# The end of attention in an eight-core transformer layer: output projection tile by tile, the last head's V products apart, one square taken from PSUM, one scaling ahead of a copy

## The chip, the cores and the metric

The kernel runs on all 8 cores of one Trainium2 chip. Each core takes one of the 8 sequences (512 rows of 256) through the whole layer, with weights of its own copy; the cores exchange nothing. The metric is the device time in microseconds of the slowest core.

## The reference, cut to what matters

```python
# attention, 16 heads of 32 (two halves of 16), causal, one sequence of n = 512 rows
Q, K, V = proj(Wq), proj(Wk), proj(Wv)             # each (b, 16, n, 32)
A1 = where(causal, Q1 @ K1.T * scaling, -inf)
A2 = where(causal, Q2 @ K2.T * scaling, -inf)
attn = softmax(A1) - lam * softmax(A2)
O = attn @ V
rms = sqrt(mean(O * O, axis=-1) + EPS)             # over the 32 values of one head
O = O / rms * rms_scale * (1.0 - LAMBDA_INIT)
x = layernorm(x + concat_heads(O) @ Wo.T)
# then a soft mixture of 8 experts: logits, dispatch softmax, slots, two weight layers, combine
x = layernorm(x + ffn(x))
```

## The kernel before, in words

Each engine runs its own fixed program, and semaphores tie them together. The attention part is written as one list, `ORDER`, of steps (kind, a, b). Every engine walks through the whole list and issues only what is its own of each step, so that the list sets the order on TensorE, VectorE (DVE), ScalarE (ACT) and GpSimd (POOL) at once. The last piece of the list is written out by hand in `attention_order()`, and that piece is what the change touches. In it `a, b = 14, 15` are the last two heads and `p, q = 2, 3` the last two groups of four heads. N = 512 rows are four tiles of 128 (`qt` 0 to 3).

The steps of that stretch:

- `T`/`TE` (head, unit 0 to 2): TensorE transposes a head's probabilities, 8, 8 and 4 blocks of 128x128 (L532), and ACT, or DVE for unit 1 of the last head, copies them to `attn_t` in SBUF (L755, L974). Two PSUM banks alternate, so a `T` waits for the copy two units back.
- `CR`, `CW`, `CD` (head): DVE makes the weights of the second softmax and scales it by them (L978, L983, L989), POOL does two of the four tiles (L847). `T` of unit 0 waits for both.
- `PW` and `PV` (group): `attn_t` times V, summed over the keys in bank 7 (`o_bank`, L553). Each of the group's four heads has 32 partitions of the bank, `o_bank[32k:32k+32]`, and the key blocks follow each other in `PV_ORDER` = 0, 1, 3, 2, each for the four heads in turn.
- `OC`: DVE copies the bank to `o_sb` (L993). `OS`: ACT squares `o_sb` into `o_sq` (L761). `MS`: TensorE averages the squares over each head (L565). `MR`: DVE adds epsilon (L998), POOL takes the power -0.5 (group 2) or ACT the root (group 3, L768; step `SQ`, L765, loads its table early). `RW`: DVE spreads the factors over 512 columns (L1007, L1012). `RT`: TensorE transposes them (L572). `RX`: DVE multiplies `o_sb` by them into `on` (L1017).
- `WR` (tile): the residual x is put in a tile's own bank by a product with the identity (L580). `WO` (group, pair of tiles): `on` of a group times `w_o`, added to that bank (L588). A tile is complete when all four groups are in; then `wo_ready` goes up.

After the list, DVE takes the four tiles in order: `bn_stats` (L1034) waits for the tile's `wo_ready`, then mean and variance (L1043), a bound (L1037) and the centred, scaled row `xn` (L1039); POOL takes the power -0.5 of the variance (L882); ACT (tiles 0, 1, L773) and DVE (tiles 2, 3, L1047) multiply by it. TensorE transposes `xn` (L600), ACT copies it out (L776), and TensorE starts the logits of the experts (L616 to L621). The dispatch products (L645) come after the eight logits.

Of the kernel before, what the change touches and what calls it, by code (L numbers as in the profile page):

```python
# [26 lines left out]
NB, N, D = 8, 512, 256  # L27
# [3 lines left out]
P = 128  # L31
# [59 lines left out]
def attention_order():  # L91
# [13 lines left out]
    for n, (_, h, u) in enumerate(scores):  # L105
# [7 lines left out]
        ("WR", 0, 0), ("WR", 1, 0), ("CR", b, 0), ("T", a, 0), ("CW", b, 0), ("T", a, 1), ("OC", p, 0), ("TE", a, 0),  # L113
        ("CD", b, 0), ("TE", a, 1), ("T", a, 2), ("TE", a, 2), ("OS", p, 0), ("WR", 2, 0), ("T", b, 0), ("MS", p, 0),
        ("MR", p, 0), ("T", b, 1), ("TE", b, 0), ("TE", b, 1), ("T", b, 2), ("PW", q, 0), ("PV", q, 0), ("TE", b, 2),
        ("SQ", 0, 0), ("PV", q, 1), ("PV", q, 3), ("PV", q, 2), ("WR", 3, 0), ("WO", 0, 0), ("OC", q, 0), ("OS", q, 0),
        ("RW", p, 0), ("MS", q, 0), ("RT", p, 0), ("MR", q, 0), ("WO", 0, 1), ("RX", p, 0), ("RW", q, 0), ("RT", q, 0),
        ("WO", 1, 0), ("WO", 1, 1), ("RX", q, 0), ("WO", p, 0), ("WO", p, 1), ("WO", q, 0), ("WO", q, 1)]
# [9 lines left out]
for step in ("MS", "RT"):  # L128
    MISC_BANK[MISC.index((step, HG - 1, 0))] = BANKS[1]
# [9 lines left out]
def layer(nc, t, out):  # L139
    ctx = ExitStack()  # L140
    with ctx:
# [165 lines left out]
        def t_seq(h, u):  # L307
            return NTU * h + u
# [27 lines left out]
        def trans_read(n):  # L336

            return trans_free[n % 2], n // 2 + 1
# [61 lines left out]
        with nc.Block() as block:  # L400
# [62 lines left out]
            def _(pe):  # L463
                mm = nc.tensor.matmul

                for kind, a, b in ORDER:
# [70 lines left out]
                    elif kind in ("PW", "PV"):  # L537
# [19 lines left out]
                        if b == PV_ORDER[-1]:  # L557
                            last.then_inc(o_ready, 1)
                    elif kind == "MS":
# [8 lines left out]
                    elif kind == "RT":  # L568

                        pe.wait_ge(wide_ready, a + 1)  # L570
                        for qt in range(NT):
# [9 lines left out]
                    elif kind == "WO":  # L581
# [5 lines left out]
                        for qt in range(2 * b, 2 * b + 2):  # L587
                            last = mm(psum[:, qt, 0:D], on[:, a, P * qt:P * qt + P], w_o[:, a, :],  # L588
                                      start=False, stop=a == HG - 1)
                            if a == HG - 1:  # L590
                                last.then_inc(wo_ready, 1)
# [122 lines left out]
            def _(act):  # L714
# [4 lines left out]
                for kind, a, b in ORDER:  # L719
# [37 lines left out]
                    elif kind == "OS":  # L757
                        act.wait_ge(o_copied, a + 1)
                        if a >= 2:
                            act.wait_ge(misc_ready, misc("MS", a - 2, 0) + 1)  # L760
                        ac(o_sq[a % 2][:], o_sb[a % 2][:], ACT.Square).then_inc(o_squared, 1)  # L761
# [146 lines left out]
            def _(dve):  # L908
# [9 lines left out]
                for kind, a, b in ORDER:  # L918
# [72 lines left out]
                    elif kind == "OC":  # L991
                        dve.wait_ge(o_ready, a + 1)
                        v.tensor_copy(o_sb[a % 2][:], o_bank).then_inc(o_copied, 1)  # L993
# [191 lines left out]
```

## Time and profile before

| | |
|---|---|
| median of 3 runs | 261.59 us (261.56 to 262.17) |
| the profiled execution | 260.48 us, slowest core 258.7 us from first to last instruction |
| spans of its cores | 256.3 to 258.7 us, slowest core 5 |
| busy shares, core 5 | PE 86%, PE weight loads 70%, DVE 77%, ACT 61%, POOL 29% |
| mean granted TensorE clock, core 5 | 0.962 of full |

The profile is of one execution and of its slowest core where no other core is named. Times in its rows count from the first instruction; durations in rows overlap at their ends, since matmuls are pipelined and the end of one is drawn over the start of the next. So the pace of a run of matmuls is read from start to start, not from a duration. An fp32 product is shown as two matmul records, a transpose as one.

### The profile page before, as it was taken

What the parts mean: (1) busy time and instruction counts of PE and PEld (TensorE: products, weight loads), DVE (VectorE), ACT (ScalarE), POOL (GpSimd) and SP (SyncE); (2) the same over time, 40 slices, a digit from 0 to 9 for tenths busy, and PEclk for the clock granted to TensorE, in tenths of its full rate; (3) what the DMA queues carried; (4) which work ended last, traced back from release to release, by engine and by line L of the source; (5) the groups of instructions that cost most, each with busy time, mean ns of one, the idle gap of its engine ahead of it and who ended that gap; (6) DMA issues with size and microseconds to landing.
All of it is one profiled execution on the core that took longest, in us unless ns stands there. A gap on an engine that the chain in (4) does not pass through costs nothing.

```text
span 258.7 us, 4390 instructions; the slowest of 8 cores (256.3 to 258.7 us)
## 1 busy us (share of the span) xinstructions
PE 222.5 (86%) x1560; PEld 182.3 (70%) x1560; DVE 198.0 (77%) x410; ACT 157.9 (61%) x446; POOL 74.7 (29%) x97
## 2 busy tenths in 40 slices
PE   0696666999879999899999959998997999999990
PEld 0572343876657777787797727777897999899990
DVE  2061657687899999999863385894899999999955
ACT  1010467687889998898874044884666499795100
POOL 5009001011212446543824072000000039094004
PEclk9999796899999999999999986999999999999997
DMA  6978859995972830000079920000049498000002
GB/s 125 330 219 182 154 182 179 276 399 210 186 164 71 180 59 4 0 4 0 4 267 285 342 82 1 0 3 0 0 168 315 181 337 302 3 0 0 3 0 82
DMA packets 10966, 34.27 MB, mean 132 GB/s; under 512 B 1600, under 2 KB 2624, under 8 KB 8640
## 3 DMA queue, kind: packets, MB, share of 16 engines
q1 hardware_dynamic: 10080, 31.17, 41.6%
q10 hardware_dynamic: 864, 2.82, 3.8%
q8 instruction: 12, 0.20, 0.3%
q14 instruction: 10, 0.08, 0.1%
HBM read 29.26 MB, written 4.72 MB: 131 GB/s over the span
## 4 chain that ended last, share of the span: by engine, by line
DVE 37%; PE 37%; DMA 15%; ACT 5%; issue 4%; POOL 2%; SPq 0%; POOLq 0%; DVEq 0%; ACTq 0%
DMA qk_scr<-stage 9%; DVE neg_max L968 7%; PE psum L532 6%; DVE w_lo L1094 5%; PE psum L480 4%; PE psum L507 3%; DMA w_qk<-in_w_qk 3%; DVE h_hi L1086 3%; DVE max_run L1098 3%; DVE prob L989 3%; DMA k_stack<-qk_scr 3%; PE psum L553 3%; DVE h_lo L1087 3%; DVE logits L1117 2%; PE psum L588 2%
## 5 line engine op out<-in xcount | busy, mean ns | idle before, releaser
L747 ACT ACTIVATE prob<-psum,neg_max 128x512 f32<-128x512 f32 (+3 forms) x128 | 65.8, 538 | 9.9 <-DVE neg_max L968 9.4
L507 PE MATMUL psum<-k_stack,q_stack 128*128 128x512 f32 (+3 forms) x128 | 40.8, 387 | 8.3 <-ACT prob L747 7.0
L968 DVE TENSOR_REDUCE neg_max<-psum 128x1 f32<-128x384 f32 (+1 forms) x96 | 43.3, 498 | 5.9 <-PE psum L517 5.0
L532 PE MATMUL psum<-ident,prob 128*128 128x128 f32 x320 | 42.6, 274 | 0.8 <-POOL prob L847 0.8
L532 PEld LDWEIGHTS psum<-ident,prob 128*128 128x128 f32 x320 | 35.9, 142 | 1.8 <-issue 1.0
L507 PEld LDWEIGHTS psum<-k_stack,q_stack 128*128 128x128 f32 x128 | 21.9, 197 | 19.9 <-ACT prob L747 14.0
L847 POOL TENSOR_TENSOR prob<-prob,weight 128x128 f32<-128x128 f32 (+1 forms) x32 | 15.8, 514 | 67.1 <-DVE weight L983 66.8
L663 PE MATMUL psum<-slots_t,w 128*128 128x128 f32 x256 | 30.0, 275 | 0.9 <-ACT slots_t L791 0.9
L663 PEld LDWEIGHTS psum<-slots_t,w 128*128 128x128 f32 x256 | 29.3, 192 | 1.2 <-issue 1.1
L480 PE MATMUL psum<-x_t,w_qk 128*128 128x256 f32 x64 | 20.9, 456 | 8.5 <-DMA w_qk<-in_w_qk 8.5
L747 ACT ACTIVATION_READ_ACCUMULATOR prob<-psum,neg_max 128x1 f32 x128 | 27.6, 216 | 0.0
L819 ACT ACTIVATE w_hi<-w 128x1024 fp32r<-128x1024 f32 x16 | 16.1, 1059 | 9.6 <-PE psum L676 7.4
L1094 DVE TENSOR_TENSOR w_lo<-w,w_hi 128x1024 fp32r<-128x1024 f32 x16 | 21.4, 1379 | 0.3 <-ACT w_hi L819 0.3
L517 PE MATMUL psum<-mask_b,ident_b 128*128 128x256 bf16 (+1 forms) x80 | 21.4, 268 | 0.0
L801 ACT ACTIVATE h_sb<-psum,b_sb 128x128 f32<-128x128 f32 x64 | 17.9, 374 | 5.5 <-PE psum L663 5.5
L480 PEld LDWEIGHTS psum<-x_t,w_qk 128*128 128x128 f32 x64 | 13.5, 235 | 10.0 <-DMA w_qk<-in_w_qk 8.5
L755 ACT ACTIVATE attn_t<-psum 128x512 f32<-128x512 f32 (+1 forms) x33 | 16.6, 507 | 5.2 <-PE psum L532 5.2
L674 PE MATMUL psum<-w_hi,h_hi 128*128 128x256 f32 x64 | 18.7, 293 | 0.7 <-DVE h_lo L1087 0.6
L989 DVE TENSOR_SCALAR prob<-prob,weight 128x512 f32<-128x512 f32 (+1 forms) x32 | 18.9, 629 | 0.0
L675 PE MATMUL psum<-w_lo,h_hi 128*128 128x256 f32 x64 | 18.1, 283 | 0.0
L676 PE MATMUL psum<-w_hi,h_lo 128*128 128x256 f32 x64 | 18.1, 282 | 0.0
L730 ACT ACTIVATE stage<-psum 128x512 fp32r<-128x512 f32 x8 | 4.8, 595 | 21.3 <-DMA qk_scr<-stage 11.3
(139 smaller groups left out, 456.3 us busy)
## 6 DMA issues: line engine op xcount, KB each, us to landing
w<-in_w SPq DMA_DIRECT2D x16, 1024.0 KB, 9.4
qk_scr<-stage SPq DMA_DIRECT2D x16, 256.0 KB
q_stack<-qk_scr SPq DMA_DIRECT2D x8, 256.0 KB, 5.2
k_stack<-qk_scr SPq DMA_DIRECT2D x8, 256.0 KB, 6.2
slot_raw<-in_slot ACTq DMA_DIRECT2D x1, 1024.0 KB, 12.6
q_stack<-qk_scr SPq DMA_DIRECT2D x8, 128.0 KB, 5.3
k_stack<-qk_scr SPq DMA_DIRECT2D x8, 128.0 KB, 7.0
b_sb<-in_b SPq DMA_DIRECT2D x1, 1024.0 KB, 9.4
```

Of the source, the lines that this page charges most:

```text
L480: last = mm(misc_bank(n)[:, cols], w_qk[:, a, b, c, :], x_t[:, c, cols], start=c == 0, stop=c == DC - 1)
L507: mm(s_bank(n)[:, col:col + KEYS[qt]], q_stack[hg % 2][:, branch, a % GH, P * qt:P * qt + P], k_stack[hg % 2][:, a % GH, 0:KEYS[qt]], star ...
L517: mm(out, ident_b[:], mask_b[:, 0:blocks, :], start=False, stop=True, skip_group_check=True)\
L532: last = mm(t_bank(n)[:, col + P * (qt - j):col + P * (qt - j) + P], prob[a % P_SLOTS][:, branch, P_COL[qt] + P * j:P_COL[qt] + P * j + P] ...
L663: last = mm(h_bank(n)[:, S * q:S * q + S], w1_sb[k][:, c, P * hc:P * hc + P], slots_t[:, c, S * e:S * e + S], start=c == 0, stop=c == DC - 1)
L674: mm(eo_bank(e), hi, w2_hi[e % 2][:, hc, :], start=hc == 0, stop=False)
L675: mm(eo_bank(e), hi, w2_lo[k][:, hc, :], start=False, stop=False)
L676: last = mm(eo_bank(e), lo, w2_hi[e % 2][:, hc, :], start=False, stop=hc == HC - 1)
L747: last = ac(prob[a % P_SLOTS][:, branch, P_COL[qt]:P_COL[qt] + KEYS[qt]], s_bank(n)[:, col:col + KEYS[qt]], ACT.Exp, scale=-1.0, bias=neg_ ...
L968: last = v.tensor_reduce(neg_max[:, a, branch, qt:qt + 1], s_bank(n)[:, col:col + KEYS[qt]], AX.X, ALU.min)
L989: last = v.tensor_scalar(p2, p2, weight2[:, a, qt:qt + 1], None, ALU.mult)
L1094: v.tensor_tensor(w2_lo[e % W_SLOTS][:, 4 * k:4 * k + 4, :], w2, w2_hi[e % 2][:, 4 * k:4 * k + 4, :].bitcast(F32), ALU.subtract).then_inc( ...
```

## The change

The hand-written tail of `ORDER` is rewritten, and four pieces of work in it change their form.

- `PW`/`PV` of the last group become `PA` (heads 12, 13 and 14, all key blocks, ahead of the last transposes of head 15) and `PB` (head 15 alone, all key blocks, after them).
- `OS` of the last group reads `o_bank` in PSUM rather than `o_sb`, and its `OC` now waits for that square. So the square comes ahead of the copy.
- `CD` of head 15 stands ahead of `OC` of group 2 on DVE.
- `WO` takes one tile at a time. Group 0's four products lie between the steps of the normalisation; those of groups 1 to 3 follow at the end tile by tile, and no longer group by group.
- `RT` of group 2 takes bank 7 and waits for the copy of that bank; `MS` and `RT` of group 3 take bank 6.

```diff
     return order + [
-        ("WR", 0, 0), ("WR", 1, 0), ("CR", b, 0), ("T", a, 0), ("CW", b, 0), ("T", a, 1), ("OC", p, 0), ("TE", a, 0),
-        ("CD", b, 0), ("TE", a, 1), ("T", a, 2), ("TE", a, 2), ("OS", p, 0), ("WR", 2, 0), ("T", b, 0), ("MS", p, 0),
-        ("MR", p, 0), ("T", b, 1), ("TE", b, 0), ("TE", b, 1), ("T", b, 2), ("PW", q, 0), ("PV", q, 0), ("TE", b, 2),
-        ("SQ", 0, 0), ("PV", q, 1), ("PV", q, 3), ("PV", q, 2), ("WR", 3, 0), ("WO", 0, 0), ("OC", q, 0), ("OS", q, 0),
-        ("RW", p, 0), ("MS", q, 0), ("RT", p, 0), ("MR", q, 0), ("WO", 0, 1), ("RX", p, 0), ("RW", q, 0), ("RT", q, 0),
-        ("WO", 1, 0), ("WO", 1, 1), ("RX", q, 0), ("WO", p, 0), ("WO", p, 1), ("WO", q, 0), ("WO", q, 1)]
+        ("WR", 0, 0), ("WR", 1, 0), ("CR", b, 0), ("T", a, 0), ("CW", b, 0), ("T", a, 1), ("CD", b, 0), ("TE", a, 0),
+        ("TE", a, 1), ("T", a, 2), ("TE", a, 2), ("WR", 2, 0), ("OC", p, 0), ("T", b, 0), ("OS", p, 0), ("T", b, 1),
+        ("TE", b, 0), ("MS", p, 0), ("PA", q, 0), ("MR", p, 0), ("T", b, 2), ("TE", b, 1), ("TE", b, 2), ("SQ", 0, 0),
+        ("PB", q, 0), ("WR", 3, 0), ("OS", q, 0), ("OC", q, 0), ("WO", 0, 0), ("MS", q, 0), ("RW", p, 0), ("WO", 0, 1),
+        ("RT", p, 0), ("MR", q, 0), ("WO", 0, 2), ("RX", p, 0), ("WO", 0, 3), ("RW", q, 0), ("RT", q, 0), ("RX", q, 0)] + [
+        ("WO", hg, qt) for qt in range(NT) for hg in range(1, HG)]
...
-for step in ("MS", "RT"):
-    MISC_BANK[MISC.index((step, HG - 1, 0))] = BANKS[1]
+MISC_BANK[MISC.index(("RT", HG - 2, 0))] = BANKS[1]
...
+                    elif kind in ("PA", "PB"):
+
+                        last_read = t_seq(GH * a + GH - (2 if kind == "PA" else 1), NTU - 1)
+                        for k in range(2):
+                            pe.wait_ge(*trans_read(last_read - k))
+                        if kind == "PA":
+                            pe.wait_ge(o_copied, a)
+                        for j in PV_ORDER:
+                            cut = N // 2 if j == PV_ORDER[0] else P * j
+                            for begin, end in ((0, cut), (cut, N))[j != PV_ORDER[0]:]:
+                                for k in range(GH - 1) if kind == "PA" else (GH - 1,):
+                                    h = GH * a + k
+                                    last = mm(o_bank[DV * k:DV * k + DV, begin:end], v_sb[:, j, DV * h:DV * h + DV],
+                                              attn_t[h % AT_SLOTS][:, T_COL[j] + begin - P * j:T_COL[j] + end - P * j],
+                                              start=begin == 0, stop=j == PV_ORDER[-1], skip_group_check=True)
+                        if kind == "PB":
+                            last.then_inc(o_ready, 1)
...
+                        if a == HG - 2:
+                            pe.wait_ge(o_copied, HG)
...
-                        for qt in range(2 * b, 2 * b + 2):
-                            last = mm(psum[:, qt, 0:D], on[:, a, P * qt:P * qt + P], w_o[:, a, :],
-                                      start=False, stop=a == HG - 1)
-                            if a == HG - 1:
-                                last.then_inc(wo_ready, 1)
+                        last = mm(psum[:, b, 0:D], on[:, a, P * b:P * b + P], w_o[:, a, :],
+                                  start=False, stop=a == HG - 1)
+                        if a == HG - 1:
+                            last.then_inc(wo_ready, 1)
...
-                        act.wait_ge(o_copied, a + 1)
+                        if a == HG - 1:
+                            act.wait_ge(o_ready, a + 1)
+                        else:
+                            act.wait_ge(o_copied, a + 1)
...
-                        ac(o_sq[a % 2][:], o_sb[a % 2][:], ACT.Square).then_inc(o_squared, 1)
+                        ac(o_sq[a % 2][:], o_bank if a == HG - 1 else o_sb[a % 2][:], ACT.Square).then_inc(o_squared, 1)
...
                         dve.wait_ge(o_ready, a + 1)
+                        if a == HG - 1:
+                            dve.wait_ge(o_squared, a + 1)
                         v.tensor_copy(o_sb[a % 2][:], o_bank).then_inc(o_copied, 1)
```

On TensorE, the products with V of the last group before, from the transposes of head 15 in units 1 and 2 on (`prob_97` is head 15, `attn_t_104` to `attn_t_107` are heads 12 to 15):

```order
L532 MATMUL psum<-ident,prob_97 128x128 [waits trans_free0]
L532 MATMUL psum<-ident,prob_97 128x128 x7
L532 MATMUL psum<-ident,prob_97 128x128 [waits trans_free1]
L532 MATMUL psum<-ident,prob_97 128x128 x3
L553 MATMUL psum<-attn_t_104,v_sb 32x256 [waits o_copied,trans_free0,trans_free1]
L553 MATMUL psum<-attn_t_105,v_sb 32x256
L553 MATMUL psum<-attn_t_106,v_sb 32x256
L553 MATMUL psum<-attn_t_107,v_sb 32x256
L553 MATMUL psum<-attn_t_104,v_sb 32x256 [waits trans_free0,trans_free1]
L553 MATMUL psum<-attn_t_105,v_sb 32x256
L553 MATMUL psum<-attn_t_106,v_sb 32x256
L553 MATMUL psum<-attn_t_107,v_sb 32x256
```

And in the change, from the last key block of `PA` on, through `PB`, to the first product with `w_o` (L570 is the line of both blocks):

```order
L570 MATMUL psum<-attn_t_104,v_sb 32x256
L570 MATMUL psum<-attn_t_105,v_sb 32x256
L570 MATMUL psum<-attn_t_106,v_sb 32x256
L531 MATMUL psum<-ident,prob_97 128x128 [waits trans_free1]
L531 MATMUL psum<-ident,prob_97 128x128 x3
L570 MATMUL psum<-attn_t_107,v_sb 32x256 [waits trans_free0,trans_free1]
L570 MATMUL psum<-attn_t_107,v_sb 32x256
L570 MATMUL psum<-attn_t_107,v_sb 32x384
L570 MATMUL psum<-attn_t_107,v_sb 32x128
L570 MATMUL psum<-attn_t_107,v_sb 32x256
L598 MATMUL psum<-x_res,ident 128x256 [waits late_in,exp_done]
L605 MATMUL psum<-w_o,on 128x256 [waits misc_free6,wo_scaled]
```

What moved: the four heads' products stood next to each other for each key block, and only behind all transposes; now three heads' products stand ahead of the last four transposes, and the fourth head's five products stand alone behind them, with the waits for the copies of both last units ahead of the first.

On TensorE, the end of the output projection before, the twelve products behind the factors' transposes of group 3:

```order
L588 MATMUL psum<-w_o,on 128x256 [waits misc_free6]
L588 MATMUL psum<-w_o,on 128x256
L588 MATMUL psum<-w_o,on 128x256 [waits misc_free6]
L588 MATMUL psum<-w_o,on 128x256
L588 MATMUL psum<-w_o,on 128x256 [waits misc_free6]
L588 MATMUL psum<-w_o,on 128x256
L588 MATMUL psum<-w_o,on 128x256 [waits misc_free6]
L588 MATMUL psum<-w_o,on 128x256
L588 MATMUL psum<-w_o,on 128x256 [waits misc_free7]
L588 MATMUL psum<-w_o,on 128x256
L588 MATMUL psum<-w_o,on 128x256 [waits misc_free7]
L588 MATMUL psum<-w_o,on 128x256
```

And in the change, the same twelve:

```order
L605 MATMUL psum<-w_o,on 128x256 [waits misc_free6]
L605 MATMUL psum<-w_o,on 128x256 [waits misc_free7]
L605 MATMUL psum<-w_o,on 128x256 [waits misc_free6] x2
L605 MATMUL psum<-w_o,on 128x256 [waits misc_free7]
L605 MATMUL psum<-w_o,on 128x256 [waits misc_free6] x2
L605 MATMUL psum<-w_o,on 128x256 [waits misc_free7]
L605 MATMUL psum<-w_o,on 128x256 [waits misc_free6] x2
L605 MATMUL psum<-w_o,on 128x256 [waits misc_free7]
L605 MATMUL psum<-w_o,on 128x256 [waits misc_free6]
```

What moved: the last group's product of the first tile (the row that waits for `misc_free7` before, `RX` of group 3) stood ninth of the twelve and stands third now. The bank of a wait has changed with the banks (`RX` of group 3 frees bank 6 now, `RX` of group 2 bank 7).

On VectorE, from the last weights to the spread of group 2's factors, before (`o_sb_92` is group 2's copy, `o_sb_93` group 3's):

```order
L983 SCALAR_TENSOR_TENSOR weight_64<-row_sum,neg_lam,inv_sum_63 128x4 [waits inverted]
L993 COPY o_sb_92<-psum 128x512 [waits o_ready]
L989 TENSOR_SCALAR prob_97<-prob_97,weight_64 128x512 [waits weighed]
L989 TENSOR_SCALAR prob_97<-prob_97,weight_64 128x384
L998 TENSOR_TENSOR mean_sq<-psum,eps_sum 128x16 [waits eps_ready,misc_ready]
L974 COPY attn_t_107<-psum 128x512 [waits misc_free6,trans_ready]
L993 COPY o_sb_93<-psum 128x512 [waits o_ready]
L1012 COPY inv_wide<-inv_rms 128x512 [waits misc_ready,inv_ready]
```

And in the change:

```order
L1003 SCALAR_TENSOR_TENSOR weight_64<-row_sum,neg_lam,inv_sum_63 128x4 [waits inverted]
L1009 TENSOR_SCALAR prob_97<-prob_97,weight_64 128x512 [waits weighed]
L1009 TENSOR_SCALAR prob_97<-prob_97,weight_64 128x384
L1015 COPY o_sb_92<-psum 128x512 [waits o_ready]
L1020 TENSOR_TENSOR mean_sq<-psum,eps_sum 128x16 [waits eps_ready,misc_ready]
L994 COPY attn_t_107<-psum 128x512 [waits misc_free6,trans_ready]
L1015 COPY o_sb_93<-psum 128x512 [waits o_squared,o_ready]
L1034 COPY inv_wide<-inv_rms 128x512 [waits misc_ready,inv_ready]
```

What moved: the two scalings of head 15 stand ahead of the copy of group 2, and the copy of group 3 waits for the square as well as for the products.

## Rows read from the trace of the kernel before

**Rows 1.** The page's first line.

```profile
span 258.7 us, 4390 instructions; the slowest of 8 cores (256.3 to 258.7 us)
```

**Rows 2.** The chain that ended last, core 5: start, us, what.

```profile
136.72 2.29 PE psum L553 x40
...
144.23 3.90 PE psum L588 x18
```

**Rows 3.** Timeline of TensorE, core 5: start, us, instruction; two products of 256 columns.

```profile
113.70 0.64 PE L553 MATMUL psum<-attn_t,v_sb 128*32 128x256 f32 x8
...
132.94 0.60 PE L580 MATMUL psum<-x_res,ident 128*128 128x256 f32 x2
```

**Rows 4.** The V products of the last group, TensorE, core 5: ns min/median/max, first and last start.

```profile
L553 PEld LDWEIGHTS psum<-attn_t,v_sb x40: 106/110/110, 136.7 to 138.4; 128*32 128x32 f32 x40
```

**Rows 5.** Timeline of TensorE, core 5, the changed stretch, with waits in brackets.

```profile
133.50 1.07 PE L532 MATMUL psum<-ident,prob 128*128 128x128 f32 x8
134.40 0.95 PE L565 MATMUL psum<-head_mean,o_sq 128*128 128x4 f32 x8
...
136.65 2.37 PE L553 MATMUL psum<-attn_t,v_sb 128*32 128x256 f32 x40
138.95 0.70 PE L580 MATMUL psum<-x_res,ident 128*128 128x256 f32 x2
139.48 1.03 PE L588 MATMUL psum<-w_o,on 128*128 128x256 f32 x4
140.59 1.02 PE L565 MATMUL psum<-head_mean,o_sq 128*128 128x4 f32 x8
...
141.94 1.03 PE L588 MATMUL psum<-w_o,on 128*128 128x256 f32 x4
143.60 0.63 PE L572 MATMUL psum<-ident,inv_wide 128*128 128x128 f32 x4 [0.63 <-DVE inv_wide L1012]
144.06 5.35 PE L588 MATMUL psum<-w_o,on 128*128 128x256 f32 x24
...
154.32 0.76 PE L616 MATMUL psum<-xn_t_hi,sn_hi 128*128 128x512 f32 x1 [1.22 <-ACT xn_t_hi L776]
```

**Rows 6.** Timeline of VectorE, core 5, the changed stretch and what follows.

```profile
132.23 1.16 DVE L989 TENSOR_SCALAR prob<-prob,weight 128x512 f32<-128x512 f32 x2
...
142.14 0.69 DVE L1017 TENSOR_TENSOR on<-o_sb,psum 128x512 f32<-128x512 f32 x1 [0.32 <-PE psum L572]
142.75 0.25 DVE L1007 RECIPROCAL inv_rms<-last_rms 128x16 f32<-128x16 f32 x1
143.03 0.43 DVE L1012 COPY inv_wide<-inv_rms 128x512 f32<-128x512 f32 x1
144.26 0.69 DVE L1017 TENSOR_TENSOR on<-o_sb,psum 128x512 f32<-128x512 f32 x1 [0.81 <-PE psum L572]
148.15 0.43 DVE L1034 BATCH_NORM_STATS2 stat<-psum 128x6 f32<-128x256 f32 x1 [3.20 <-PE psum L588]
...
150.42 0.39 DVE L1034 BATCH_NORM_STATS2 stat<-psum 128x6 f32<-128x256 f32 x1
...
151.84 0.77 DVE L1047 TENSOR_SCALAR xn<-xn,small 128x256 f32<-128x256 f32 x2
```

**Rows 7.** Timeline of ScalarE, core 5: last copy of probabilities, and the square.

```profile
136.76 0.38 ACT L755 ACTIVATE attn_t<-psum 128x256 f32<-128x256 f32 x1 [1.56 <-PE psum L532]
...
139.81 0.63 ACT L761 ACTIVATE o_sq<-o_sb 128x512 f32<-128x512 f32 x1 [1.15 <-DVE o_sb L993]
```

**Rows 8.** Two cores by stretch: from, to, us, busy of each engine, PEclk.

```profile
core 3: us, PE busy (x) PEld busy (x) DVE busy (x) ACT busy (x) POOL busy (x), PEclk, DMA share, GB/s
...
154.30:161.40 7.10, 7.10 (x29) 5.48 (x28) 4.91 (x11) 4.30 (x10) 2.04 (x1) 0.83 0.00 1
...
core 5: us, PE busy (x) PEld busy (x) DVE busy (x) ACT busy (x) POOL busy (x), PEclk, DMA share, GB/s
...
154.30:161.40 7.10, 7.08 (x19) 5.55 (x20) 4.27 (x9) 3.35 (x7) 2.57 (x2) 0.57 0.00 1
```

## The prediction

> **What bounds the kernel now.** I read the page first, then the chain of waits, then the timelines of the four engines over the changed stretch, and last the table by stretch for the clock. The slowest core is core 5, 258.7 us from first to last instruction [rows 1]. The chain that ended last goes over TensorE through the changed stretch: its V products are one piece of it, and the products with `w_o` are another [rows 2]. TensorE has hardly a gap there. The waits in brackets are one of 0.63 us, for the spread factors of group 3, and small ones of 0.1 to 0.2 that show only as a distance between starts [rows 5]. So whatever is added to TensorE between 133.5 and 144 us is paid in full, unless it fits into that one wait. Behind the projection the chain is DVE's: from the first tile's statistics at 148.15 to the fourth's at 150.42, 0.76 us a tile, while TensorE had finished all four tiles between 148.1 and 149.41 (144.06 + 5.35) [rows 5, 6]. The fourth tile thus waited 1.0 us for DVE. From its statistics the chain runs over `xn` (done 152.61) to the first logits product at 154.32 [rows 5, 6].
>
> The paces that I use: a transpose 0.11 (eight from 133.50 to 134.40), a product with `w_o` 0.43 (12 in 5.35 us), TensorE's start 0.14 behind the copy that it waits for (copy done 143.46, start 143.60) [rows 5, 6].
>
> **The change, part by part.**
>
> *The V products in two blocks.* This decides the case. A head writes 32 partitions of the bank, and the array works on the four heads side by side. Four heads' products of 256 columns took 0.64 us, one product of 256 columns over the full width 0.60 [rows 3]. So a block of V products costs its columns and not its heads: the whole block held TensorE from 136.65 to 138.95, 2.30 us, and its result was there after 2.37 [rows 5]. `PA` with three heads goes through the same five stretches of columns, and so does `PB` with one. I take 2.30 for each, where one block of 2.30 stood before. The lower bound is a price by heads, 1.72 and 0.58, by which the split costs nothing.
>
> Now the times. `CD` starts one copy earlier than 132.23 and so ends well before its 133.39 (132.23 + 1.16) [rows 6], but TensorE is free for head 15 only at 132.94 + 0.43 = 133.37 [rows 3], so it starts at 133.37 for 133.50: -0.13 (between -0.13 and 0). The copy and square of group 2 that come later for it have slack, since their average stands behind eight more transposes now. `PA` takes the place of the last four transposes: 136.65 - 0.13 - 0.44 = 136.08, to 138.38. The transposes go to 138.82. Their copy starts as it did, 0.11 behind the end of that slot (136.76 for 136.65), and takes 0.38 [rows 5, 7]; TensorE starts `PB` 0.14 later, at 138.93 + 0.38 + 0.14 = 139.45. Before, the copy lay beside the first V products, which did not need it; now nothing stands on TensorE to cover it, a stall of 0.63 us. `PB` is done at 141.82 for 139.02: -0.13 + 2.30 + 0.63 = **+2.80**.
>
> *From the finished bank to the factors of group 3.* Before, copy and square lay one behind the other, and the average `MS` began 1.57 us behind the bank (140.59), 0.15 behind the square (139.81 + 0.63) [rows 5, 7]. With the square from PSUM it could begin at 141.82 + 0.05 + 0.63 + 0.15 = 142.65. I take the square's 0.63 from its row; up to 0.06 more would be hidden, because TensorE has x of tile 3 (0.53, the distance 138.95 to 139.48) and one product with `w_o` first: 141.75 + 0.53 + 0.43 = 142.71 [rows 5]. The average with the four transposes behind it took 1.35 (140.59 to 141.94); the change puts one product between, so the transposes of group 2 end their slot at 142.71 + 1.35 + 0.43 = 144.49. `RX` of group 2 follows 0.20 later (142.14 for 141.94), and from its start to the transposes of group 3 it took 1.46 (reciprocal and spread are queued on DVE behind it) [rows 5, 6]. So those start at 144.69 + 1.46 = 146.15 for 143.60. Waited for behind it on TensorE: the last products of group 0 end at 144.49 + 0.86 = 145.35, so TensorE stands for 0.80. From bank to here 4.33 us for 4.58: **-0.25**. What the square gains, the swap of the products' places mostly gives back, as RX, queued ahead of the reciprocal, hangs on a later transpose.
>
> *The projection by tiles.* Behind the transposes (0.46) TensorE has two products for tile 0, to 146.61 + 0.86 = 147.47. The third needs `RX` of group 3, which ended 1.35 behind the start of the transposes (144.26 + 0.69 - 143.60) [rows 5, 6]: 147.50 + 0.14 = 147.64. Ten products remain, 4.32 us, and 0.16 until the last is written: 152.12 for 149.41. From the transposes 5.97 us for 5.81: **+0.16**.
>
> *The statistics.* The tiles now come 1.30 us apart, more than DVE's 0.76, so DVE waits for each and takes the fourth at once, at 152.16. Before it was 1.01 late. **-0.97**, and from there everything runs as it did. The extreme of the gain would be all of 1.01, and its least is 0.97 less the 0.1 or so that a wait for each tile costs.
>
> Sum: 2.80 - 0.25 + 0.16 - 0.97 = **+1.74 us**. The logits start at 156.06 for 154.32. The profiled execution took 260.48 us, so 262.2; it lies 1.1 below the median of the runs shown, and the same step on 261.59 gives **263.3**. The weights of the experts come from the queue of SyncE, which does not wait for anything that the change moves before the slots, so a later start of the logits moves all behind it.
>
> A check by TensorE alone: between 133.50 and 149.41, 15.9 us, it had 28 transposes (3.1), the V block (2.3), 17 products of 256 columns (7.3) and two averages (0.9 each: 140.59 to 141.94 less four transposes), 14.4 or so in all. So 1.5 of waiting can vanish at most, and the block adds 2.30: the last product comes at least 0.8 later, and 0.97 on DVE makes that -0.2 us. Without a change of clock or of the block's price the list can't be faster by more.
>
> **The weight loads.** One thing could make the single-head block dearer than 2.30: its ten matmuls use the same 32 columns of the array, and each has its own weight load of 0.11 us [rows 4]. In the products with `w_o` the same position is used by every matmul, and 24 of them kept 0.22 us each, the pace of their columns (144.06 + 5.35) [rows 5], so I add nothing. The upper bound is 10 x 0.11 = 1.1. The Trainium skill, TensorE: Matmul & The Clock Gate, The mechanism, says that a weight load runs beside a matmul in flight only if it targets another group of rows. By that rule the loads of `PB` would lie open; the rows with `w_o` speak against it.
>
> **The rivals.**
>
> - *The array gives a lone head its speed back.* If the price goes by heads, the split costs only its stall and gives 1.74 - 2.30 = -0.56: 261.0. For it: no row shows a single head alone. Against it: the full-width product at 0.60 beside four heads at 0.64 [rows 3]. Chance 0.07, mostly within 0.3%.
> - *The clock doesn't fall ahead of the logits (the other side).* On core 5 the mean granted clock over the first 7.1 us of the logits was 0.57, which is half speed, 1.2 GHz, for six of them; on core 3 it was 0.83 [rows 8]. What TensorE did before: from the last product at 149.41 to the logits at 154.32 it had only transposes. After the change that stretch is 152.12 to 156.06, shorter by 1.0. If the slowest core keeps 2.4 GHz for it, 0.43 x 7.1 = 3.05 us come back at most: 1.74 - 3.05 = -1.3, 260.3. If it only does as core 3 (0.17 x 7.1 = 1.2 lost), 1.85 come back, -0.1, 261.5. It decides only if it happens on all eight cores, since the slowest counts. Against it: each wait that I add on TensorE works the other way. Chance 0.10, 0.06 of it faster.
> - *The weight loads lie open.* 1.74 + 1.1 = +2.8, 264.4. Chance 0.04.
> - *More stands behind the same steps,* such as the two waits of 0.63 and 0.80 growing, because DVE's average of group 2 stands ahead of the copy of head 15's unit 1: +2.3, 263.9. Chance 0.05.
>
> **How the numbers follow.** My forecast has 0.74. Its own range is 262.6 to 264.0: the terms at their ends (0.13, 0.1, 0.06) and some 0.5 for other phases of the clock. Changes under 0.3% (0.8 us) can't be told from none here. Slower by more: 0.74 + 0.04 + 0.05 = 0.83; within: 0.05 + 0.04 = 0.09; faster: 0.06 + 0.02 = 0.08. For 8 in 10 the range goes down to the case of core 3's clock, 261.4, and up past the weight loads, 264.6.
>
> **What would show it.** The timeline of TensorE must show 30 records of V products (`PA`) in some 2.3 us, then four transposes, a gap of about 0.6 that ends with ACT's `attn_t`, and ten records in some 2.3 us. If those ten take 0.6 us, my price is wrong; if 3.4, the loads are open. The square must start right behind the bank, at about +0.05, ahead of the copy. A wait of some 0.8 must stand before the transposes of group 3. DVE's four `bn_stats` must lie 1.3 us apart, each waiting for `psum`. The logits must start 1.7 us later than before, measured from the product with x of tile 2 (132.94 before). The prediction falls if `PB` is cheap or if the mean clock of the logits on the slowest core is near 1.

## The result, and the profile after

The change takes 263.07 us, the kernel before 261.65 on the same chips (22 runs of each). In some executions the cores of one half of the chip run at a lower clock and the time is some per cent longer; all ratios here leave these out. The ratio is 1.0049, with a 95% interval from 1.0032 to 1.0067, so +1.3 us (0.8 to 1.8). It is slower, as forecast; the forecast was 263.3, +1.7.

The slowest core of the profiled execution is core 7. Its TensorE over the changed stretch, in the columns of [rows 5]:

```profile
133.33 0.60 PE L598 MATMUL psum<-x_res,ident 128*128 128x256 f32 x2
133.77 1.95 PE L531 MATMUL psum<-ident,prob 128*128 128x128 f32 x16
135.55 0.95 PE L581 MATMUL psum<-head_mean,o_sq 128*128 128x4 f32 x8
136.43 2.36 PE L570 MATMUL psum<-attn_t,v_sb 128*32 128x256 f32 x30
138.72 0.66 PE L531 MATMUL psum<-ident,prob 128*128 128x128 f32 x4
139.85 2.35 PE L570 MATMUL psum<-attn_t,v_sb 128*32 128x256 f32 x10 [0.47 <-ACT attn_t L772]
...
143.09 0.95 PE L581 MATMUL psum<-head_mean,o_sq 128*128 128x4 f32 x8
...
146.51 0.63 PE L590 MATMUL psum<-ident,inv_wide 128*128 128x128 f32 x4 [0.63 <-DVE inv_wide L1034]
146.98 5.53 PE L605 MATMUL psum<-w_o,on 128*128 128x256 f32 x24
...
156.49 0.77 PE L633 MATMUL psum<-xn_t_hi,sn_hi 128*128 128x512 f32 x1 [1.22 <-ACT xn_t_hi L796]
```

This core is 0.39 us behind core 5 of the execution before (x of tile 2: 133.33 for 132.94 in [rows 3]); 0.39 off each start gives the times of the prediction. The two rows of L570 are the case: 30 matmuls of three heads take 2.36 us, 10 matmuls of one head 2.35, and 40 of four heads took 2.37 [rows 5]. Between them stand four transposes and the gap that ends with ACT's copy `attn_t`. The 16 transposes in one row are head 15's first two units, with no average between them any more.

ScalarE, the rows that answer to [rows 7]:

```profile
139.41 0.38 ACT L772 ACTIVATE attn_t<-psum 128x256 f32<-128x256 f32 x1 [3.94 <-PE psum L531]
...
142.23 0.60 ACT L781 ACTIVATE o_sq<-psum 128x512 f32<-128x512 f32 x1 [0.92 <-PE psum L570]
```

The square starts 0.03 after the bank is complete (139.85 + 2.35 = 142.20) and takes 0.60 from PSUM, where it took 0.63 from SBUF.

VectorE, the rows that answer to [rows 6]:

```profile
145.06 0.69 DVE L1039 TENSOR_TENSOR on<-o_sb,psum 128x512 f32<-128x512 f32 x1 [0.80 <-PE psum L590]
...
147.18 0.69 DVE L1039 TENSOR_TENSOR on<-o_sb,psum 128x512 f32<-128x512 f32 x1 [0.81 <-PE psum L590]
148.66 0.43 DVE L1056 BATCH_NORM_STATS2 stat<-psum 128x6 f32<-128x256 f32 x1 [0.79 <-PE psum L605]
...
149.95 0.43 DVE L1056 BATCH_NORM_STATS2 stat<-psum 128x6 f32<-128x256 f32 x1 [0.65 <-PE psum L605]
...
151.25 0.43 DVE L1056 BATCH_NORM_STATS2 stat<-psum 128x6 f32<-128x256 f32 x1 [0.33 <-PE psum L605]
...
152.54 0.43 DVE L1056 BATCH_NORM_STATS2 stat<-psum 128x6 f32<-128x256 f32 x1 [0.33 <-PE psum L605]
```

The statistics are 1.29 us apart and each waits for TensorE. Before, three of the four ran without a wait; [rows 6] has the first and the fourth, and these are the two between them on core 5:

```profile
148.72 0.40 DVE L1034 BATCH_NORM_STATS2 stat<-psum 128x6 f32<-128x256 f32 x1
...
149.57 0.40 DVE L1034 BATCH_NORM_STATS2 stat<-psum 128x6 f32<-128x256 f32 x1
```

So the path to the logits is 1.78 us longer. From the first product with x (L580 before, L598 after, tiles 0 and 1) to the first logits product it is 24.50 us on core 5 before and 26.28 on core 7 after; the other seven cores after lie within 0.01 of that. Before, six cores have 24.50 and cores 2 and 7 have 24.75; the 0.25 is the clock's and is taken up at the end. I call this the distance below, and 24.50 is what I compare with. Where did 0.5 us of the 1.78 go? The granted clock over the logits shows it, the same kind of table as [rows 8], on three cores of the change:

```profile
core 5: us, PE busy (x) PEld busy (x) DVE busy (x) ACT busy (x) POOL busy (x), PEclk, DMA share, GB/s
156.10:163.20 7.10, 6.54 (x30) 4.96 (x31) 5.96 (x13) 5.34 (x12) 3.13 (x2) 1.00 0.00 1
core 6: us, PE busy (x) PEld busy (x) DVE busy (x) ACT busy (x) POOL busy (x), PEclk, DMA share, GB/s
156.10:163.20 7.10, 7.10 (x30) 5.45 (x29) 4.79 (x11) 4.32 (x11) 1.92 (x1) 0.84 0.01 1
core 7: us, PE busy (x) PEld busy (x) DVE busy (x) ACT busy (x) POOL busy (x), PEclk, DMA share, GB/s
156.10:163.20 7.10, 6.71 (x17) 5.35 (x18) 4.57 (x10) 3.33 (x6) 2.94 (x2) 0.55 0.00 1
```

Cores 0 to 5 of the change ran the logits at 2.4 GHz throughout (1.00); core 6 and core 7 had 1.2 GHz for a part (0.84 and 0.55). Before the change all eight cores had a part at 1.2 GHz there. What that is worth shows in the start of the first logits product and of the first dispatch product (`disp_hi`), first on core 7 of the change, then on its core 0:

```profile
156.49 0.77 PE L633 MATMUL psum<-xn_t_hi,sn_hi 128*128 128x512 f32 x1 [1.22 <-ACT xn_t_hi L796]
...
173.84 0.47 PE L662 MATMUL psum<-disp_hi,xn_hi 128*128 128x512 f32 x1
```

```profile
155.92 0.47 PE L633 MATMUL psum<-xn_t_hi,sn_hi 128*128 128x512 f32 x1 [1.22 <-ACT xn_t_hi L796]
...
170.85 0.47 PE L662 MATMUL psum<-disp_hi,xn_hi 128*128 128x512 f32 x1
```

17.35 us where a part runs at the low clock, 14.93 at the full one throughout. I call this the logits stretch. Before, it was 16.1 to 17.4 on the eight cores; after, 14.9 on six, 16.2 and 17.35 on two. What follows it, from the first dispatch product to the core's last instruction, did not change: 87.0 to 87.7 us on every core before and on every core after (260.9 - 173.84 = 87.1 on core 7, 258.0 - 170.85 = 87.2 on core 0).

### The profile page after: what moved, and what is told of

Same layout as the page of the kernel before. It is cut to its first block, busy times and chain, and to the rows that moved or that the text cites. A ratio compares the mean times of both kernels' runs of the same rounds, so it can differ in the third digit from the quotient of the medians.

```text
span 260.9 us, 4388 instructions; the slowest of 8 cores (257.5 to 260.9 us)
## 1 busy us (share of the span) xinstructions
PE 225.5 (86%) x1560; PEld 184.5 (71%) x1560; DVE 198.7 (76%) x410; ACT 158.3 (61%) x446; POOL 74.8 (29%) x97
## 4 chain that ended last, share of the span: by engine, by line
PE 39%; DVE 34%; DMA 15%; ACT 5%; issue 3%; POOL 2%; SPq 0%; POOLq 0%; DVEq 0%; ACTq 0%
DMA qk_scr<-stage 9%; DVE neg_max L988 7%; PE psum L531 6%; DVE w_lo L1116 5%; PE psum L506 4%; PE psum L479 4%; DMA x_t<-in_x_t 3%; DVE h_hi L1108 3%; DVE max_run L1120 3%; DMA k_stack<-qk_scr 3%; DVE h_lo L1109 3%; PE psum L605 2%; DVE prob L1009 2%; DVE logits L1139 2%; PE psum L570 2%
## 5 line engine op out<-in xcount | busy, mean ns | idle before, releaser
L506 PE MATMUL psum<-k_stack,q_stack 128*128 128x512 f32 (+3 forms) x128 | 41.5, 393 | 7.0 <-ACT prob L764 6.5
L479 PE MATMUL psum<-x_t,w_qk 128*128 128x256 f32 x64 | 20.3, 444 | 9.3 <-DMA x_t<-in_x_t 9.3
L764 ACT ACTIVATION_READ_ACCUMULATOR prob<-psum,neg_max 128x1 f32 x128 | 27.3, 214 | 0.0
L839 ACT ACTIVATE w_hi<-w 128x1024 fp32r<-128x1024 f32 x16 | 16.1, 1057 | 9.6 <-PE psum L693 7.4
```

Source lines behind the costliest of these rows:

```text
L479: last = mm(misc_bank(n)[:, cols], w_qk[:, a, b, c, :], x_t[:, c, cols], start=c == 0, stop=c == DC - 1)
L506: mm(s_bank(n)[:, col:col + KEYS[qt]], q_stack[hg % 2][:, branch, a % GH, P * qt:P * qt + P], k_stack[hg % 2][:, a % GH, 0:KEYS[qt]], star ...
L764: last = ac(prob[a % P_SLOTS][:, branch, P_COL[qt]:P_COL[qt] + KEYS[qt]], s_bank(n)[:, col:col + KEYS[qt]], ACT.Exp, scale=-1.0, bias=neg_ ...
```

## The experiments

Theory: a block of V products costs TensorE its columns, however many heads are in it, so the split adds 2.3 us and bares one copy; all the rest of the change is a gain; and the clock over the logits, which depends on how TensorE idled ahead of them, gives some of the loss back. Rivals: a lone head is cheap and the loss comes from the later order; the tile order gains nothing; the clock costs nothing.

**The V block whole again, all else as changed.**

```diff
-        ("TE", b, 0), ("MS", p, 0), ("PA", q, 0), ("MR", p, 0), ("T", b, 2), ("TE", b, 1), ("TE", b, 2), ("SQ", 0, 0),
-        ("PB", q, 0), ("WR", 3, 0), ("OS", q, 0), ("OC", q, 0), ("WO", 0, 0), ("MS", q, 0), ("RW", p, 0), ("WO", 0, 1),
+        ("TE", b, 0), ("MS", p, 0), ("MR", p, 0), ("T", b, 2), ("TE", b, 1), ("PW", q, 0), ("PV", q, 0), ("TE", b, 2), ("SQ", 0, 0),
+        ("PV", q, 1), ("PV", q, 3), ("PV", q, 2), ("WR", 3, 0), ("OS", q, 0), ("OC", q, 0), ("WO", 0, 0), ("MS", q, 0), ("RW", p, 0), ("WO", 0, 1),
```

> The change with the V products of the last group as one block of four heads again, behind all transposes, as before; all else as in the change. Theory (a block of V products costs its columns whatever its heads, so the split added a second 2.3 us and a bare wait of 0.6): the distance from the first product with x to the first logits product, 24.50 us before and 26.28 in the change, comes to 23.3, since the rest of the change is worth -1.2. The time comes to about 260.4. Rival (the split is cheap, the loss lies in the later order, with the factors' transposes waiting for the copy): the distance stays near 26, the time at 263.

> The change with the whole V block, the same kernel as in the first set, beside the filled one on one chip: 1.9 us under the kernel before, as there.

This kernel was measured twice: 0.9927 (0.9897 to 0.9957) and 0.9917 (0.9885 to 0.9949) of the kernel before. The distance is 23.4 on every core, 1.1 under before. So without the split the change is a gain. TensorE on core 0 the second time:

```profile
134.43 0.64 PE L531 MATMUL psum<-ident,prob 128*128 128x128 f32 x4
134.99 2.37 PE L552 MATMUL psum<-attn_t,v_sb 128*32 128x256 f32 x40
137.28 0.70 PE L598 MATMUL psum<-x_res,ident 128*128 128x256 f32 x2
```

The block starts right behind the transposes, with no gap: the copy of the last unit runs beside it. The time fell by 1.9 and 2.2, more than the 1.1 of the distance. In the profiled executions only five and three of the eight cores showed the low clock over the logits, where all had it before; that this is the rest of the gain is likely, but these two runs alone don't show it.

**The split alone.** The kernel before, with `PA` and `PB` in the places that they have in the change. The code of the two steps is that of the change; below is the list alone.

```diff
-        ("MR", p, 0), ("T", b, 1), ("TE", b, 0), ("TE", b, 1), ("T", b, 2), ("PW", q, 0), ("PV", q, 0), ("TE", b, 2),
-        ("SQ", 0, 0), ("PV", q, 1), ("PV", q, 3), ("PV", q, 2), ("WR", 3, 0), ("WO", 0, 0), ("OC", q, 0), ("OS", q, 0),
+        ("MR", p, 0), ("T", b, 1), ("TE", b, 0), ("PA", q, 0), ("TE", b, 1), ("T", b, 2), ("TE", b, 2),
+        ("SQ", 0, 0), ("PB", q, 0), ("WR", 3, 0), ("WO", 0, 0), ("OC", q, 0), ("OS", q, 0),
```

> The kernel before with the V products split three heads and one, and nothing else. Theory: TensorE pays 2.3 for the second block and 0.63 for the wait on the last copy, so the distance from the first product with x to the first logits product goes from 24.50 to 27.4 and the time to about 264.5. Rival (price by heads): only the wait is paid, 25.1, and the time is 262.2.

Measured: 264.76 us, ratio 1.0110 (1.0072 to 1.0147), +2.9 us. TensorE of core 5:

```profile
131.06 1.03 PE L597 MATMUL psum<-x_res,ident 128*128 128x256 f32 x4
...
137.44 2.36 PE L571 MATMUL psum<-attn_t,v_sb 128*32 128x256 f32 x30
139.74 0.66 PE L532 MATMUL psum<-ident,prob 128*128 128x128 f32 x4
140.86 2.35 PE L571 MATMUL psum<-attn_t,v_sb 128*32 128x256 f32 x10 [0.47 <-ACT attn_t L772]
...
158.49 0.71 PE L633 MATMUL psum<-xn_t_hi,sn_hi 128*128 128x512 f32 x1 [1.22 <-ACT xn_t_hi L793]
```

The distance is 27.43, +2.93, against 27.4 expected; 27.7 on four cores whose clock had fallen by the last transposes of `xn`. All eight cores show the low clock over the logits, as before, and here the time (+2.9) moved by as much as the distance. The two experiments bracket the change from both sides, and they agree on the price of the split: 2.93 added to the kernel before, 26.28 - 23.37 = 2.91 taken from the change.

**The tiles alone.** The kernel before, with `WO` by tile and the last twelve products in tile order. Below is the list alone; `WO` takes one tile at a time by the code of the change.

```diff
-        ("SQ", 0, 0), ("PV", q, 1), ("PV", q, 3), ("PV", q, 2), ("WR", 3, 0), ("WO", 0, 0), ("OC", q, 0), ("OS", q, 0),
+        ("SQ", 0, 0), ("PV", q, 1), ("PV", q, 3), ("PV", q, 2), ("WR", 3, 0), ("WO", 0, 0), ("WO", 0, 1), ("OC", q, 0), ("OS", q, 0),
-        ("RW", p, 0), ("MS", q, 0), ("RT", p, 0), ("MR", q, 0), ("WO", 0, 1), ("RX", p, 0), ("RW", q, 0), ("RT", q, 0),
-        ("WO", 1, 0), ("WO", 1, 1), ("RX", q, 0), ("WO", p, 0), ("WO", p, 1), ("WO", q, 0), ("WO", q, 1)]
+        ("RW", p, 0), ("MS", q, 0), ("RT", p, 0), ("MR", q, 0), ("WO", 0, 2), ("WO", 0, 3), ("RX", p, 0), ("RW", q, 0), ("RT", q, 0),
+        ("RX", q, 0)] + [("WO", hg, qt) for qt in range(NT) for hg in range(1, HG)]
```

> The kernel before with the output projection tile by tile, and nothing else. Theory: DVE no longer is 1.0 us late with the fourth tile's statistics, TensorE waits 0.16 for the last group's first factor product: -0.8, distance 23.7, time about 260.8. Rival (the statistics wait for nothing that tiles change, since all tiles end as late): distance 24.5 to 24.7, time 261.6 to 261.8.

Measured: 259.49 us, ratio 0.9935 (0.9904 to 0.9965), -1.7 us. The distance is 23.74, -0.76 for the -0.8 expected. The other 0.9 goes with the clock: five of eight cores had the low clock over the logits, where all had it before. The time was outside what I expected (260.8), on the good side.

**The tiles undone.** The change, with the last twelve products group by group.

```diff
-        ("WO", hg, qt) for qt in range(NT) for hg in range(1, HG)]
+        ("WO", hg, qt) for hg in range(1, HG) for qt in range(NT)]
```

> The change with the last twelve products with w_o group by group again (group 1 to 3, four tiles each), all else as in the change. Theory: the wait of 0.16 before the first tile's last product goes and DVE's lateness of 0.97 with the fourth tile comes back, distance 26.28 + 0.81 = 27.1; and since TensorE is idle for longer ahead of the logits, the half clock is seen over the logits on all eight cores, where the change shows it on two: time about 264.5. Rival (the tile order has nothing to do with the clock): distance 27.1, but two or three cores with the half clock, time 263.8.

Measured: 264.17 us, ratio 1.0103 (1.0077 to 1.0130). The distance is 27.04 on the one core whose clock fell after the logits began (0.76 more than the change, as the tiles alone took 0.76 away), and 27.2 to 27.3 on the others. All eight cores show the low clock over the logits. DVE on core 0 is as it was before the change, back to back:

```profile
150.27 0.43 DVE L1056 BATCH_NORM_STATS2 stat<-psum 128x6 f32<-128x256 f32 x1 [3.20 <-PE psum L605]
...
150.84 0.40 DVE L1056 BATCH_NORM_STATS2 stat<-psum 128x6 f32<-128x256 f32 x1
...
151.69 0.40 DVE L1056 BATCH_NORM_STATS2 stat<-psum 128x6 f32<-128x256 f32 x1
...
152.54 0.40 DVE L1056 BATCH_NORM_STATS2 stat<-psum 128x6 f32<-128x256 f32 x1
```

Over all profiled executions without added products, the low clock over the logits stands on 32 of 32 cores where the tail goes by groups (before, the split alone, the square alone, this one) and on 18 of 40 where it goes by tiles (the change, whole block twice, tiles alone, two and two).

**The square alone.** The kernel before, with `OS` of group 3 from `o_bank` ahead of `OC`, and the banks of the change. Below are the order and the square; the banks and the waits are those of the change.

```diff
-        ("SQ", 0, 0), ("PV", q, 1), ("PV", q, 3), ("PV", q, 2), ("WR", 3, 0), ("WO", 0, 0), ("OC", q, 0), ("OS", q, 0),
+        ("SQ", 0, 0), ("PV", q, 1), ("PV", q, 3), ("PV", q, 2), ("WR", 3, 0), ("WO", 0, 0), ("OS", q, 0), ("OC", q, 0),
...
-        ac(o_sq[a % 2][:], o_sb[a % 2][:], ACT.Square).then_inc(o_squared, 1)
+        ac(o_sq[a % 2][:], o_bank if a == HG - 1 else o_sb[a % 2][:], ACT.Square).then_inc(o_squared, 1)
```

> The kernel before with the last square read from PSUM ahead of its copy, with the banks of the change for the averages and transposes, and nothing else. Theory: the average could begin 0.7 earlier, but TensorE is busy with the two products of group 0 until 140.35 of 140.59, so only 0.24 are gained: distance 24.26, time 261.3, which can't be told from no change by its time. Rival (the whole of a copy comes off the chain): distance 23.8. Rival on the other side (the later copy holds up the factors' transposes): over 24.5.

Measured: 261.39 us, ratio 1.0011 (0.9987 to 1.0035): no difference. The distance is 24.18 on four cores and 24.43 on the four whose clock had fallen by the last transposes of `xn`, so -0.32 against 24.50 and 24.75, where 24.26 (-0.24) was expected. The average starts right behind the two products of group 0 (140.79 behind 139.93 on core 5). The size is near that of the theory, and it can't be seen in the time.

**Two heads and two.** The change, with heads 12 and 13 in the first block and 14 and 15 in the second.

```diff
-                                for k in range(GH - 1) if kind == "PA" else (GH - 1,):
+                                for k in ((0, 1) if kind == "PA" else (2, 3)):
```

> The change with the V products split two heads and two instead of three and one. Theory (price by columns): each block holds TensorE for 2.3 as before, distance 26.3, the same time as the change, about 263. Rival (price by heads or by weight loads in one place of the array): the second block is longer by a fraction of a us if loads count, or the first shorter: the distance moves by over 0.2.

Measured: 262.84 us, ratio 1.0065 (1.0041 to 1.0089); distance 26.28, as in the change. The two blocks on core 7, twenty matmuls each:

```profile
135.18 2.35 PE L570 MATMUL psum<-attn_t,v_sb 128*32 128x256 f32 x20
138.59 2.35 PE L570 MATMUL psum<-attn_t,v_sb 128*32 128x256 f32 x20 [0.47 <-ACT attn_t L772]
```

10, 20, 30 and 40 matmuls have all taken 2.35 to 2.37 now. Neither the heads nor their weight loads set the price.

**Unread products ahead of the logits.** To hold the clock, six products (identity times `w_o`, to bank 7, which nobody reads before it is overwritten) go where TensorE idles; the layer's output is computed as before. Put into the kernel before, into the change, and into the change with the whole block:

```diff
+                def idle(*columns):
+                    for n in columns:
+                        mm(psum[:, 7, 0:n], ident[:], w_o[:, 0:2, :].rearrange("p h d -> p (h d)")[:, 0:n],
+                           start=True, stop=True)
+                pe.wait_ge(*misc_read(misc("RT", HG - 2, 0)))
+                pe.wait_ge(*misc_read(misc("RT", HG - 1, 0)))
                 for qt in range(NT):
+                    idle(*((256, 256), (128,), (256,), ())[qt])
                     pe.wait_ge(xn_done[qt // (NT // 2)], qt % (NT // 2) + 1)
                     for c in range(DC):
                         last = nc.tensor.transpose(psum[:, 4 + c, P * qt:P * qt + P],
                                                    xn[:, qt, P * c:P * c + P], ident[:])
                 last.then_inc(xt_ready, 1)
+                idle(256, 256)
```

> The kernel before with six products that nobody reads (identity times w_o, to bank 7) put on TensorE in its idle places between the output projection and the logits; the output is computed as before. It tells what the granted clock is worth there. Theory (the clock falls because TensorE idles there, and the logits run on TensorE's pace): every core shows the clock at 1 over the logits, the stretch from the first logits product to the first dispatch product takes 14.9 us on each core, where it took 16.1 to 17.4 before; the time falls by 1.2 to 2.0, to about 260. Rival (the clock costs nothing there since DVE's maximum and softmax set the pace): the stretch stays over 16 or the time stays within 0.3 of 261.6.

Measured in the kernel before: 259.41 us, ratio 0.9929 (0.9898 to 0.9961), -1.9 us. The granted clock over the logits is 1.00 on all eight cores, here core 0 with its first logits and first dispatch product:

```profile
155.28 0.47 PE L625 MATMUL psum<-xn_t_hi,sn_hi 128*128 128x512 f32 x1 [0.35 <-ACT xn_t_hi L785]
...
170.19 0.47 PE L654 MATMUL psum<-disp_hi,xn_hi 128*128 128x512 f32 x1
```

14.91 us, and 14.90 to 14.93 on all eight cores; the distance is 24.50 on all eight (within 0.01), also where it was 24.75. Six products more, and the kernel is faster by 1.9 us. The work of the logits is the same, the path to them is no shorter than 24.50, and the rest behind them is 87.0 to 87.7 as before; what changed is the granted clock, and it was the price.

> The change with the same six unread products in TensorE's idle places ahead of the logits. Theory: the change's own cost is all path (1.78) and the clock gave a part of it back on most cores; with the clock held on both sides the difference between the two filled kernels is the whole 1.78: distance 26.3, logits stretch 14.9 on every core, time about 1.8 above the filled kernel before. Rival (the change saves something else after the logits): the difference of the two filled kernels stays at 1.3 or 1.4.

Measured in the change: distance 26.3 and logits stretch 14.9 on every core, ratio 1.0024 of the kernel before (0.9992 to 1.0055). Against the 0.9929 of the filled kernel before, that is some 2.5 us for the 1.8 that the distances say. With the two intervals taken together it is about 1.3 to 3.7, so the time alone hardly tells theory and rival apart. The traces do: a saving behind the logits would show in the stretch from the first dispatch product on, and that is 87.0 to 87.7 us both before and after.

> The change with the V products whole again, and with the six unread products. Theory: the gains add, since one is path ahead of the logits and the other the logits' pace: distance 23.4, logits stretch 14.9 on every core, time about 1.1 below the filled kernel before, 3 below the kernel before (about 258.5). Rival (the products delay the transposes now that the last rows of xn come sooner): distance 23.7 or more, and the sum of the gains is less by that.

> The change with the whole V block and the six unread products, beside the one without them on one chip. If the clock is worth its rows (logits stretch 14.9 for up to 17.3 on the worst core), it is 1 to 1.5 us under the kernel without them, 3 under the kernel before. If the slowest core is mostly one whose clock had not fallen, no difference.

Measured with the whole block: 0.9899 (0.9861 to 0.9937) the first time and 0.9887 (0.9861 to 0.9913) the second, where the median is 258.62 us, beside 259.71 for the same kernel without the products. The distance is 23.4 and the logits stretch 14.9 on every core. It is 2.6 and 3.0 us under the kernel before, and clearly better than both kernels of this case. That it also beats its own unfilled form by 1.1 us is likely from the medians, but the intervals of the two ratios overlap (0.9885 to 0.9949, 0.9861 to 0.9913). The gains of path (1.1) and clock (1.9) were expected to add up to 3; 2.6 and 3.0 agree with that.

## Why the prediction was right, and where it missed

In the time of core 5 before (0.39 off each start of core 7):

| step | forecast | measured |
|---|---|---|
| head 15's transposes start | 133.37 | 133.38 |
| `PA` starts | 136.08 | 136.04 |
| last four transposes | 138.38 | 138.33 |
| `PB` starts | 139.45 | 139.46 |
| bank complete | 141.82 | 141.81 |
| average of group 3 | 142.71 | 142.70 |
| transposes of group 3's factors | 146.15 | 146.12 |
| last product with `w_o` done | 152.12 | 152.12 |
| fourth tile's statistics | 152.16 | 152.15 |
| logits start | 156.06 | 156.10 |

**The V block.** Right in mechanism and size, and shown by undoing it, by doing it alone and by the split in two and two. The 2.80 to the bank was 2.79. What carried the forecast was one comparison, four heads' products at 0.64 beside one full-width product at 0.60 [rows 3].

**The bared copy.** Right: the gap ends with ACT's `attn_t`, as forecast, and `PB` starts within 0.01 of the forecast.

**The square ahead of the copy.** Right that it is mostly hidden: from the bank to the transposes of group 3's factors it is 4.31 us for the 4.33 forecast and the 4.58 before. Alone it is worth 0.3 in distance and nothing measurable in time.

**The statistics.** Right: -0.97 and +0.16 forecast, -0.76 in distance when the tiles are alone, for -0.81, and +0.76 when they are undone.

**The weight loads.** The rival is refuted: ten matmuls of one head, each with its load, take 2.35 us. The Trainium skill (TensorE: Matmul & The Clock Gate, The mechanism) makes another group of rows the condition for a load beside a matmul in flight, apart from loads into a background weight buffer, which no run here tests. By that condition alone the loads would lie open, since all ten use the same rows of the array; the measurement decides against it here.

**From the logits on.** This is the step that missed: "from there everything runs as it did". It did not. The stretch from the first logits product to the dispatch products was 16.1 to 17.4 us before and 14.9 on six cores after, since the clock no longer fell on them. I had this as a rival, at 0.10, with the condition that it happen on all eight cores. In the profiled execution the slowest core was in fact one that still had the low clock (0.55), with 26.28 + 17.35 = 43.63 us for the 24.50 + 17.36 = 41.86 of the slowest core before: +1.77. But summed in the same way the average core went from 41.09 to 41.65, only +0.56. The cores reach this stretch up to 2.8 us apart (the first product with x stands at 128.60 on core 2 and at 131.37 on core 1), so a core with the full clock can be nearly the slowest: core 1 took 259.6 for core 7's 260.9. So a part of the gain can arrive while one or two cores lack it. The measured +1.3 lies between the two figures, and that this is the reason is argued, not shown: the interval (0.8 to 1.8) reaches up to the 1.78 of the distance as well. That the time came out within 0.4 of the forecast in spite of this step is in part luck, as in another execution more or fewer cores may keep the clock. The rival's price was too high too: it gave back "3.05 us at most" for core 5's clock, and a core that keeps 2.4 GHz gains 17.36 - 14.92 = 2.4. What is shown is that the clock goes with the tile order (32 of 32 cores against 18 of 40), and that holding it is worth 1.9 us in the kernel before.

## What to carry to other kernels

Here products that write different quarters of the partitions ran side by side, and a block of them cost its columns, not its heads. Count such a block by its columns before you split it to start some heads early: the second block cost the full price again (2.3 us), and it bared the copy that the whole block hid (0.6 us). When the path to a stage is shortened or lengthened, look also at what TensorE did ahead of the stage; here holding its clock was worth 1.9 us, as much as the whole lengthening of the path (1.8). Measure such a change by the distance between two marks in the trace, core by core. Among cores whose clock did the same, it repeated within 0.03 us, while the intervals of the time are 0.2 to 0.4% on each side (0.5 to 1 us).

## What the runs showed of the hardware that was not expected

- Whether the clock falls over the logits depends on what TensorE does ahead of them. By groups, TensorE had only transposes from 149.41 to 154.32 before the change, and every core fell to 1.2 GHz for a part of the logits; by tiles, that stretch is 0.9 us shorter (4.91 to 3.98) and 22 of 40 cores kept 2.4 GHz; with six products of 128 or 256 columns in it, 32 of 32 kept it. The low clock costs 1.2 to 2.4 us in the eight logits.
- A clock that falls early also slows the last transposes of `xn`. Cores 5 and 7 of the kernel before:

```profile
152.24 0.86 PE L600 MATMUL psum<-ident,xn 128*128 128x128 f32 x4 [0.56 <-DVE xn L1047]
```

```profile
150.74 1.12 PE L600 MATMUL psum<-ident,xn 128*128 128x128 f32 x4 [0.55 <-DVE xn L1047]
```

  The distance is 24.50 or 24.75 before, 24.18 or 24.43 with the square alone, 27.43 or 27.68 with the split alone: the same 0.25 in all three. Where the tail goes by tiles, no core of 40 shows it.
- ScalarE's square of 128x512 took 0.60 from PSUM on all eight cores of the change and 0.63 from SBUF on all eight before.
